# Row tiles moved by 64 bytes, and the down weights' low part taken after the next rows

### Which function is being tuned?

```python
# E = 16 experts, K = 2, D = 512, I = 352, CAP = 256 slots per expert, 2048 tokens
buf = zeros((E, CAP, D)).at[e, posc].add(x_pairs)
g = einsum('ecd,eid->eci', buf, W1)
u = einsum('ecd,eid->eci', buf, W3)
h = silu(g) * u
out = einsum('eci,edi->ecd', h, W2)
y = weighted sum of each token's two rows of out
gs = silu(xt @ Ws1.T); us = xt @ Ws3.T
shared = (gs * us) @ Ws2.T
return y + shared
```

### What was edited?

`bias_b` (64 bytes per partition) is allocated behind `x_sb` and no longer ahead of it, so that the `x_sb` tiles lie 64 bytes lower and what follows them stays. `total` (64 bytes) is allocated ahead of `xT_hi`, so that the row tiles 0 and 1 and `logit`, `choice` and `weight` lie 64 bytes higher, and what follows stays. In VectorE's order, `weight_low` for k = 2 moves from ahead of the last chunk's product to behind `slot_rows_low`, which makes the low part of the next expert's rows.

```diff
--- before.py
+++ after.py
@@ -133,12 +133,12 @@
         half_power = sb("half_power", [P, Q])
         neg_half_power = sb("neg_half_power", [P, Q])
         gamma_c = sb("gamma_c", [P, 4])
-        bias_b = sb("bias_b", [P, E])
 
 
         x_base = here()
         x_sb = [sb(f"x_sb{r}", [P, NT, D]) for r in range(3)]
         x_bytes = NT * D * 4
+        bias_b = sb("bias_b", [P, E])
         ctx_base = here()
         ctx_sb = sb("ctx_sb", [P, 2, N])
         wqk_sb = sb("wqk_sb", [P, 2, DC])
@@ -214,6 +214,7 @@
         xn = [sb("xn0", [P, NT, D]),
               nc.alloc_sbuf_tensor_at("xn1", [P, NT, D], F32, offset=sim0_base + sim_bytes)]
         xn.extend([xn[0], nc.alloc_sbuf_tensor_at("xn3", [P, NT, D], F32, offset=set0_base + sim_bytes)])
+        total = sb("total", [P, TILES])
         xT_hi = [sb(f"xT_hi{r}", [P, DK, CAP], F32R) for r in range(2)]
         xT_lo = [sb(f"xT_lo{r}", [P, DK, CAP], F32R) for r in range(2)]
         for r in range(2):
@@ -237,7 +238,6 @@
         best_i = nc.alloc_sbuf_tensor_at("best_i", [P, TILES, 8], U32, offset=ctx_base + TILES * 8 * 4)
         choice = sb("choice", [P, 2, TILES])
         weight = sb("weight", [P, 2, TILES])
-        total = sb("total", [P, TILES])
         mask = sb("mask", [P, TILES, E], BF16)
         slot = sb("slot", [P, 2, TILES])
         upper_half = sb("upper_half", [P, 2, TILES])
@@ -1510,12 +1510,13 @@
                 n = SHARED + 2 * i + r
                 e = 2 * i + r
                 for k, m in enumerate(expert_order):
-                    if more:
+                    if more and k < 2:
                         weight_low(k, 1 - r, 3 * e + 4 + k)
                     product(n, m, k)
                     hidden_low(n, m, k)
                 if more:
                     slot_rows_low(n + 1, 1 - r)
+                    weight_low(2, 1 - r, 3 * e + 6)
 
             slot_rows_low(SHARED, 0)
             with dve.Fori(0, E // 2 - 1) as i:
```

### Where does the old version spend its time?

The page is one execution under the profiler, slowest core; times in us unless marked ns, Lnnn a source line. Parts: engine busy times, 40 slices in busy tenths (PEclk is TensorE's granted clock), DMA queues, the critical chain, the costliest instruction groups (busy, mean ns, idle before and its releaser), DMA issues.

```text
span 461.5 us, 7843 instructions
## 1 busy us (share of the span) xinstructions
PE 398.7 (86%) x2660; PEld 341.4 (74%) x2660; DVE 304.2 (66%) x735; ACT 286.6 (62%) x549; POOL 190.2 (41%) x181
## 2 busy tenths in 40 slices
PE   4800475988998999999999999999999999999991
PEld 2200135768985788999998889988889998888990
DVE  0399878989967864984537676666667666666720
ACT  3489665256997563544366667776666687666631
POOL 2123431333164421244824455654445664544322
PEclk9955595999999999999999999999999999999997
DMA  7810066132030654033668998889898888889333
GB/s 224 296 47 1 1 238 225 52 131 35 14 48 0 200 187 71 2 46 47 232 126 256 263 245 205 226 218 257 256 271 229 217 208 245 240 256 270 51 47 45
DMA packets 28811, 71.87 MB, mean 156 GB/s; under 512 B 3344, under 2 KB 3600, under 8 KB 28784
## 3 DMA queue, kind: packets, MB, share of 16 engines
q1 hardware_dynamic: 19440, 50.58, 32.8%
q0 software_dynamic: 9344, 20.98, 23.9%
HBM read 50.57 MB, written 20.97 MB: 155 GB/s over the span
## 4 chain that ended last, share of the span: by engine, by line
PE 70%; ACT 15%; DVE 7%; issue 3%; POOL 2%; DMA 1%; POOLq 0%; SPq 0%; DVEq 0%; ACTq 0%
PE gu_bank L479 11%; PE gu_bank L481 11%; PE gu_bank L480 11%; PE y_bank L479 7%; PE y_bank L480 6%; PE y_bank L481 6%; PE bank_t L468 4%; PE bank_t L452 4%; ACT signs L828 4%; ACT signs L839 3%; PE bank_t L460 2%; PE gu_bank L578 2%; PE bank_t L534 2%; DVE x_sb L1311 1%; ACT adj L764 1%
## 5 line engine op out<-in xcount | busy, mean ns | idle before, releaser
L479 PE MATMUL gu_bank<-xT_hi,w_hi 128*128 128x256 f32 (+1 forms) x512 | 146.1, 285 | 0.5 <-ACT up_u L783 0.5
L481 PE MATMUL gu_bank<-xT_hi,w_lo 128*128 128x256 f32 (+1 forms) x512 | 144.9, 283 | 0.0
L480 PE MATMUL gu_bank<-xT_lo,w_hi 128*128 128x256 f32 (+1 forms) x512 | 144.8, 283 | 0.0
L1656 POOL DMA_INDIRECT out<-y_sb,slot_token x32 | 68.2, 2132 | 95.5 <-ACT y_sb L1032 90.6
L1436 DVE TENSOR_TENSOR w_lo<-w_raw,w_hi 128x1408 fp32r<-128x1408 f32 (+1 forms) x64 | 76.6, 1218 | 38.6 <-ACT w_hi L802 38.6
L479 PEld LDWEIGHTS gu_bank<-xT_hi,w_hi 128*128 128x128 f32 (+1 forms) x512 | 96.2, 188 | 3.1 <-issue 2.2
L480 PEld LDWEIGHTS gu_bank<-xT_lo,w_hi 128*128 128x128 f32 (+1 forms) x512 | 96.2, 188 | 0.2
L481 PEld LDWEIGHTS gu_bank<-xT_hi,w_lo 128*128 128x128 f32 (+1 forms) x512 | 96.3, 188 | 0.0
L802 ACT ACTIVATE w_hi<-w_raw 128x1408 fp32r<-128x1408 f32 (+4 forms) x80 | 70.6, 920 | 0.4
L789 ACT ACTIVATE hidden_hi<-hidden 128x256 fp32r<-128x256 f32 (+1 forms) x72 | 29.8, 414 | 57.5 <-DVE hidden L1501 46.2
L479 PE MATMUL y_bank<-w_hi,hidden_hi 128*128 128x512 f32 (+1 forms) x144 | 60.7, 422 | 3.8 <-POOL hidden_lo L1618 3.4
(11 more groups left out here) (198 smaller groups left out, 689.3 us busy)
## 6 DMA issues: line engine op xcount, KB each, us to landing
w_raw<-in_W1T SPq DMA_DIRECT2D x16, 704.0 KB, 5.5
w_raw<-in_W3T SPq DMA_DIRECT2D x16, 704.0 KB, 6.2
w_raw<-in_W2T SPq DMA_DIRECT2D x16, 512.0 KB, 4.2
x_sb<-in_x SPq DMA_DIRECT2D x4, 1024.0 KB, 6.1
out<-x_sb SPq DMA_DIRECT2D x4, 1024.0 KB, 4.7
xn_rows<-xn SPq DMA_DIRECT2D x4, 1024.0 KB, 4.4
out<-y_sb POOLq DMA_DIRECT2D x8, 512.0 KB, 5.8
w_raw<-in_W2T SPq DMA_DIRECT2D x16, 192.0 KB, 4.8
```

The source lines that it names most:

```text
L479: nc.tensor.matmul(dst, w[0], v[0], start=first, stop=False)
L480: nc.tensor.matmul(dst, w[0], v[1], start=False, stop=False)
L481: return nc.tensor.matmul(dst, w[1], v[0], start=False, stop=last)
L1656: nc.gpsimd.indirect_dma_start(out=out_rows[:, :], out_offset=bass.IndirectOffsetOnAxis(ap=slot_token[:, at:at + 1], axis=0), in_=y_sb[e % ...
```

### How long did it take before?

| | before |
|---|---|
| median of 3 runs | 463.03 us (462.77 to 463.31) |
| profiled execution, its own time | 463.26 us |
| its span | 461.5 us |
| granted TensorE clock, mean | 0.945 (1.00 from 186 to 449 us) |
| PE busy | 398.7 us, 86% |
| DVE / ACT / POOL busy | 66% / 62% / 41% |
| loads of W2 into the raw tile (512 KB and 192 KB) | issued at 301.31 and 301.87 us; median 4.2 and 4.8 us to landing |
| VectorE idle ahead of its next piece of weights, at 306.37 us, waiting for ScalarE's high part | 2.50 us |
| the chain through one steady down multiply (128x512), between 300 and 302 us | 0.23 to 0.24 us |
| down weight loads waiting for hidden_lo of VectorE, 220 to 440 us | 6.9 us in 15 waits |

### What was predicted before the run?

The prediction took TensorE to set the pace in the loop over the 16 experts. From 463.0 us it took 4.4 for the ended wait and 0.3 for the 64 bytes: 458.3 us, range 452.0 to 460.8.

### What happened to the run time?

New time over old: 0.9827, so faster.

| | before | after |
|---|---|---|
| median time | 462.93 us (462.77 to 463.31) | 455.01 us (454.56 to 455.33) |
| ratio after to before | | 0.9827 (95% interval 0.981 to 0.9844) |
| profiled execution, own time / span | 463.26 / 461.5 us | 454.56 / 452.8 us |
| one expert of the loop, mean of 15 | 13.505 us | 13.082 us |
| its gate and up products, from their first multiply to the first transposition | 8.129 us | 8.011 us |

Run once more beside a run of the kernel before on another chip, the change took 455.62 us against 462.91 us, a ratio of 0.9854 (0.9833 to 0.9874).

What follows compares the result with a forecast made beforehand.

Steps and rivals of the forecast that it cites:

- The main cause: Expert loop, down product: TensorE's wait for hidden's low part ends with VectorE's new order; 15 x 0.29 = 4.4 us gained.
- The late load: Next down weights' load, issued about 304.1 instead of 301.31 us, lands near 309.5, just before ScalarE's use at 310.04.
- ScalarE's slack: In the expert loop, ScalarE and the chain behind it were said to have over 1 us to spare.
- The way to a slower kernel: Later load stalls ScalarE past its slack; TensorE loses 0.6 us per expert; 467.7 us, chance of slower 0.07.
- the 64 bytes: Gate and up multiplies: perhaps 3 ns too many on each of some 1,650; 0.3 us counted, up to 5 or more left to range.
- the two terms: Gains subtracted together: 4.4 us from ending the down product's wait, 0.3 us from the gate and up multiplies' moved addresses.

### Why was the prediction right, and which term it mis-sized?

The change took the kernel from 462.9 to 455.0 us. The forecast was 458.3 us, with 452.0 to 460.8 as the range.

**The main cause, as forecast.** In the loop over the experts VectorE worked 1.75 us on the next down weights' low part while the last chunk's hidden product waited for it, and TensorE then stood 0.29 us in each of 15 experts. The forecast put this at 15 x 0.29 = 4.4 us. The kernel with the new order alone, all addresses as before, took 458.31 us against 462.5 for the kernel before beside it, and one expert 13.212 us against 13.505: 0.293 us, 15 times, 4.4 us. This is the larger part of the gain.

**The late load, as forecast.** The price was to be a later free buffer for the down weights, within ScalarE's slack. In the expert read, the second part of the load is issued at 300.19 us, takes 4.9 us and is used at 305.33, about 0.2 us after it has landed; over 14 loads the margin is 0.2 to 1.8 us, where the forecast had about half a microsecond. The way to a slower kernel that the forecast named, a ScalarE stalled on that load past its slack, did not come about in the change. It is near, though. In the fastest run of all, with the weights moved instead of the rows, one of these loads came late:

```profile
292.12 1.51 ACT L802 ACTIVATE w_hi<-w_raw 128x1536 fp32r<-128x1536 f32 x1 [0.76 <-DMA w_raw<-in_W2T]
```

That expert still took 12.83 us, as did every second one beside it, so 0.76 us of stall stayed within ScalarE's slack, which the forecast had put at over 1 us.

**The term that was mis-sized: the 64 bytes.** The forecast saw that the gate and up multiplies step (from start to start) at 120 ns and the down multiplies at 117 for the same columns, found no row for the cause, and counted 0.3 us, leaving up to 5 us or more to the range. So the range allowed for the outcome, while the 0.3 us itself came from no measurement. The step fell from 119.8 to 117.8 ns in the loop and from 119.7 to 115.5 ns in shared passes. The gate and up products of one expert take 8.011 us and no longer 8.129; one expert is 13.212 - 13.082 = 0.130 us shorter by it, 15 x 0.130 = 2.0 us. Between the last turn of the adjacency and the second expert another 80.49 - 79.75 = 0.7 us is gained (with the order alone it is 80.50; in the second profile of the change 79.84, so this term is known to about a tenth). That makes 2.7 us where 0.3 us was counted. The medians of the order alone and of the whole change, taken at different times, lie 3.3 us apart. Of the 7.9 us between the medians of before and after, 4.4, 2.0 and 0.7 are placed; the other 0.8 are not.

**That it is the addresses is shown, why is not.** With the weights moved up by the same 64 bytes and the rows left where the change had put them, the step was 119.8 ns again. With the weights moved and the rows at their old addresses it was 114.1 ns, and the kernel took 450.28 us, the fastest of all. So the place of the moving tile (the rows) to the stationary tile (the weights) decides whether the step is short. How short is not decided by it alone: with the rows 64 bytes off on either side the multiplies run at 113.3 or at 117.7 ns, and two executions of the changed kernel ran the same 21 steps of one shared pass in 2.38 and in 2.47 us. In the loop the change stays on the 117.7 for all 68 multiplies of an expert, while the run with the weights moved goes down to 113.3 after the first 20; most of its further gain comes from that (gate and up 7.791 us against 8.011, the down product 4.227 against 4.283), and why it does so is not known. With the rows 128 bytes up the step was 118.5 in the loop and 119.7 in the shared passes, so a rule modulo 128 bytes is not the whole of it. What in the memory or in TensorE makes the difference was not found.

**What the forecast left out.** It added the two terms, as if each were paid by itself. They are not independent: with the new addresses alone and the old order, the gate and up products are as short as in the whole change (8.018 us), yet one expert still takes 13.500 us and the kernel 461.05 against 462.5. A chain of waits that closes on itself once per expert took 13.5 us: the low part of the last chunk's hidden values, the last six down multiplies, the next expert's first 20 gate and up multiplies, ScalarE's SiLU, then the splits and hidden values on ScalarE and VectorE with the 1.75 us piece among them, and the next low part. The other 48 gate and up multiplies of an expert are not on it, and what they saved became a longer wait (8.7 us in 15 waits where it was 6.9). The new order took the piece out of this ring, and only then did the shorter steps in the loop count. In the whole change no VectorE wait is left in the down product, and TensorE alone sets the pace.

### What carries over to other kernels?

An engine in order delays what stands behind a long piece of work for a later stage: put that piece where the engine idles anyway, and check that the buffer it frees has slack, part by part (here the load was issued 3 us nearer to its use, and its second part had 0.2 to 1.8 us to spare). Before counting what a faster multiply brings, look whether a wait at its end is set by a ring that leaves it out; here it brought next to nothing in the loop until that wait was gone. Where the steps of like multiplies differ, it is worth moving the moving and the stationary tiles against each other and timing both ways: in this loop 64 bytes gave 117.8 ns with the rows moved and 114.1 with the weights moved. Read more than one pass and more than one profile, as the same addresses ran at two levels.

### What did the runs show of the hardware?

The start address of the moving tile to that of the stationary tile changed the step of an fp32r multiply of 256 columns in the loop from 119.8 ns (no difference) to 117.8 (rows 64 bytes up) and 114.1 (weights 64 bytes up), at granted clock 1.00 throughout. With 64 bytes between them the steps come in one of two even runs, 113.3 or 117.7 ns in the mean, which hold for dozens of multiplies; the same pass of one kernel was on the first in one execution and on the second in another (2.38 and 2.47 us for 21 steps). The down product, of 512 columns, got shorter too when its weights moved up by 64 bytes, from 4.283 to 4.210 us.

The Trainium skill, page "SBUF — State Buffer", section "🔬 SBUF: two separate sides", says that on the engine side only the port pair that VectorE and GpSimd share causes contention, and that TensorE never waits on anyone; its section "A bandwidth-pool intuition that's wrong (but worth ruling out)" gives weight loads a second independent read port. No run here shows which port the lost time belongs to, but a step that depends on how the two operands of TensorE lie to each other (119.8 against 114.1 ns) does not fit with two wholly independent reads, and the measurement decides.

The Trainium skill, page "TensorE: Matmul & The Clock Gate", section "Wait — 56ns, not 53.3ns?", has the warm step of back-to-back multiplies as columns over 2.4 GHz plus about 2.5 ns; by that an estimate for 256 columns is 109.2 ns. The traces, where each multiply has a weight load of its own, do not reach it: 119.8 ns in the loop before, and 113.3 in the shortest stretches of any run.

The granted clock in the stretches 147 to 150 and 150 to 153 us was 1.00 and 1.00 (all at 2.4 GHz) in one execution of the kernel after and 0.52 and 0.91 (almost all of the first at 1.2 GHz) in another, after the same idle time of 2.4 us of TensorE ahead of it. The stretch around it took 12.81 us in the first and 14.29 in the second, and spans are best compared after such a stretch is taken out.
